# A decoder block on one core: two products of ones fewer at the start, and others moved behind the scores

**Profiler page.** One profiled execution on the slowest core, in us unless ns is written; L12 is line 12 of the kernel. 1 busy time (PEld: TensorE's weight loads), 2 busy tenths in 40 slices (PEclk: granted clock), 3 DMA queues, 4 the chain that ended last, 5 costly groups with the idle time before them and its releaser, 6 DMA issues. The chain is left out here.

```text
span 462.8 us, 13001 instructions
## 1 busy us (share of the span) xinstructions
PE 395.7 (86%) x4865; PEld 293.2 (63%) x4865; DVE 347.8 (75%) x1648; ACT 192.1 (42%) x368; POOL 129.6 (28%) x160
## 2 busy tenths in 40 slices
PE   8999999988699999999997446977969696978776
PEld 3477777765257667675776123867658575767766
DVE  3799999984434445353656899999999999999560
ACT  1465555573634434342564205242432625242420
POOL 1222222260000000000000154664928284573500
PEclk9999999998889999999999557597876969695787
DMA  8990000021569999999200000000000000000000
GB/s 250 424 414 15 0 0 0 1 93 32 234 213 389 428 405 420 430 420 421 112 2 0 0 1 3 4 11 4 13 1 2 12 1 11 1 12 4 11 4 12
DMA packets 9042, 55.66 MB, mean 120 GB/s; under 512 B 788, under 2 KB 4372, under 8 KB 4628
## 3 DMA queue, kind: packets, MB, share of 16 engines
q1 hardware_dynamic: 8852, 54.46, 29.6%
q10 hardware_dynamic: 144, 0.59, 0.4%
HBM read 54.14 MB, written 0.92 MB: 119 GB/s over the span
## 5 line engine op out<-in xcount | busy, mean ns | idle before, releaser
L1265 PE MATMUL PS<-b_hi,AR 128*128 128x16 f16 x896 | 54.8, 192 | 18.5 <-DVE AR L934 18.5
L1265 PEld LDWEIGHTS PS<-b_hi,AR 128*128 128x128 f16 x896 | 54.1, 107 | 21.6 <-DVE AR L934 21.6
L766 DVE TENSOR_REDUCE max<-PS 128x1 f32<-128x1500 f32 x16 | 27.5, 1721 | 43.9 <-PE PS L1132 43.9
L1266 PE MATMUL PS<-b_lo,AR 128*128 128x16 f16 x896 | 54.8, 192 | 0.0
L1266 PEld LDWEIGHTS PS<-b_lo,AR 128*128 128x128 f16 x896 | 54.2, 107 | 0.0
L346 POOL TENSOR_TENSOR xn<-xn,cexp 128x1280 f16<-128x1280 f16 x14 | 33.6, 2398 | 63.4 <-DVE cand L878 57.5
L331 POOL TENSOR_SCALAR idf<-idx 128x64 f32<-128x64 uint16 x14 | 3.5, 252 | 164.1 <-DVEq L894 163.9
L1155 PE MATMUL PS<-AR 125*64 125x128 f32 x768 | 45.5, 275 | 0.0
L1155 PEld LDWEIGHTS PS<-AR 125*64 125x64 f32 x768 | 41.4, 137 | 2.2 <-issue 0.2
L1235 PE MATMUL PS<-XT,KB 128*128 (+1 forms) x112 | 29.8, 413 | 11.6 <-ACT AR L588 11.3
L867 DVE FIND_INDEX8 idx<-val,PS 128x8 uint16<-128x32 f32 x224 | 37.7, 188 | 0.0
(11 more groups left out here) (143 smaller groups left out, 840.0 us busy)
## 6 DMA issues: line engine op xcount, KB each, us to landing
AR<-ctx SPq DMA_DIRECT2D x16, 1536.0 KB, 9.1
AR<-ctx_t SPq DMA_DIRECT2D x10, 1500.0 KB, 9.7
XT<-ctx_t SPq DMA_DIRECT2D x6, 1500.0 KB, 10.0
KB<-pack_b SPq DMA_DIRECT2D x1, 1280.0 KB, 28.3
XA<-pack_q SPq DMA_DIRECT2D x1, 1024.0 KB, 4.9
out<-res SPq DMA_DIRECT2D x7, 128.0 KB, 1.8
KA<-pack_a ACTq DMA_DIRECT2D x1, 578.0 KB, 4.6
XA<-x SPq DMA_DIRECT2D x2, 224.0 KB
```

Source lines behind the costliest of these rows:

```text
L766: ch.did(nc.vector.tensor_reduce(max2[:, :], PS[:, 0:NG, 0:TG * ROWS], AX.XY, ALU.max))
L1265: mm(o, pick_u[:, n, :], b_hi[:, :, n], start=True, stop=False)
L1266: last = mm(o, pick_u[:, n, :], b_lo[:, :, n], start=False, stop=True)
```

**Timings so far.**

- time, median of 3 runs: 463.76 us (463.26 to 465.18)
- the profiled execution's own time: 464.55 us
- its span in the profile: 462.8 us
- PE busy: 395.7 us (86%), x4865
- DVE busy: 347.8 us (75%), x1648
- ACT busy: 192.1 us (42%), x368
- POOL busy: 129.6 us (28%), x160
- mean granted TensorE clock: 0.867 of full speed

**Reference program.**

```python
x = x + attn(layernorm(x), w_qkv, w_proj, b_proj)
x = x + xattn(layernorm(x), ctx, ctx, wq, wk, wv, w_proj, b_proj)
x = x + ffn(layernorm(x), gamma, beta, w_q, keys_p, down, up)

# attn
q, k = rope(q), rope(k)
attn = softmax(einsum('bhqd,bhkd->bhqk', q, k) * scale)
out = einsum('bhqk,bhkd->bhqd', attn, v)
return out @ w_proj.T + b_proj
```

**Patch.** The first run of products of ones has five instead of seven. In step -1 two of them stay where they are (no scores are made in that step). In steps 0 and 1 two stand behind the second half of the scores, where they stood ahead of it. Their number in the steps is the same.

```diff
             pe.wait_ge(s["ground_done"], 1)
-            keep_busy(7)
+            keep_busy(5)
             pe.wait_ge(s["ka_in"], 16)
...
                 if within(p + 2):
                     turn_rows(p + 2, par)
-                if at(p, -1) or at(p, 0) or at(p, 1):
+                if at(p, -1):
                     keep_busy(2)
                 if within(p):
                     scores1(p, par, 1)
+                if at(p, 0) or at(p, 1):
+                    keep_busy(2)
                 if at(p, PAIRS):
                     turn_four(0)
```

**Estimate beforehand.** From 8 to 20 us TensorE and VectorE were taken to alternate, VectorE waiting behind unread products of ones. Savings of 1.7 + 0.8 = 2.5 us gave 463.8 - 2.5 = 461.3 us, range 459.6 to 463.6.

**After the run.** The edit hardly moved the run time (-0.43%).

The changed kernel takes 462.61 us (median of 15 executions, 461.51 to 464.25), the kernel before on the same chips 464.85 us (15 executions, 462.76 to 466.10). The ratio is 0.9957, with a 95% interval of 0.9940 to 0.9974: 2.0 us won (0.0043 x 464.85), between 1.2 and 2.8 us; the two medians lie 2.24 us apart. The profiled execution took 461.82 us, its span is 460.0 us.

A forecast was written before the change was run, and what follows sets the result against it.

The forecast's parts named there:

- the edge of half a per cent: Whole kernel: gain almost on the half-per-cent bound, 461.4 us; chances 0.50 faster, 0.43 same, 0.07 slower.
- The sum: Up to the softmax of step 0: 1.7 us from fewer first products plus 0.8 us from the move, 2.5 us.
- Nothing gives it back, and the loads shift along.: After the softmax of step 0: both engines nearly full, VectorE 18.70 and TensorE 19.36 of 20 us, so 2.5 us stays.
- a microsecond either way: Later stretches, where the granted clock moves between two levels: may add or take a microsecond.
- The moved products fill time in which TensorE waited for VectorE.: Steps 0 and 1: products of ones moved behind the scores fill TensorE's waits for VectorE; no separate size given.
- The way to slower: Early clock drop to 1.2 GHz: ten microseconds at half rate return the gain, add some 2 us; about 466 us, slower 0.07.

**Why the prediction was right, and where it was loose.**

**The main cause.** VectorE waited 2.9 us for TensorE in the first 19 us, while TensorE worked through products of ones; the change takes 2.33 us of these waits away (1.00, 0.52 and 0.81 us) and the lead is 2.44 us when the softmax of step 0 starts. The kernel became 0.43% faster, 2.0 us, with an interval of 1.2 to 2.8 us.

**The predicted time.** 461.3 us with a range of 459.6 to 463.6 held the measured 462.61 us. The gain of 2.5 us lies within the measured interval. Of the 1.3 us between 461.3 and 462.61 us, 1.1 come from the starting point: the kernel before had taken 463.76 us in three executions and took 464.85 us in the fifteen beside the changed kernel. The chances put the gain on the edge of half a per cent, 0.50 for more and 0.43 for less; at 0.43% it came out just short of it.

**The sum, 1.7 us for two products fewer at the start (four passes 0.43 us apart) and 0.8 us for the move behind the scores.** Right for the start of the softmax, where each part was measured alone. With five first products and nothing moved the softmax of step 0 led by 1.27 us, with the move alone by 0.84 us; the 0.81 us wait ahead of the softmax vanished with the move and stayed, at 0.80 us, without it. The first transpose started 1.6 us earlier, not 1.7, since the rows are normalised only then. In the whole time neither part alone was clear of the noise (0.9993, 0.9976 to 1.0009, and 0.9985, 0.9967 to 1.0003); only both together were. And this term has no single value: the first passes of ones run at half rate until a moment that differs between executions, so the seven products ended at 10.36 us in one trace and at 9.87 us in another of a kernel with the same start. Four traces with the old start have the softmax of step 0 at 17.99 to 18.59 us, five with the new one at 15.98 to 16.44 us: 2.3 us apart on average. That the first pair of traces gave 2.44 us, so close to the 2.5 us forecast, is in part luck.

**"Nothing gives it back, and the loads shift along."** True to the end of the self-attention: the lead is 2.48 us at the softmax of step 14 and 2.50 us in a second trace. Behind it this was the loose step. There TensorE idles for stretches of 1.4 to 2.0 us, the granted clock falls to 1.2 GHz (0.50 in the windows), and when it falls or rises against the work differs between executions. The twelve products of the second cross-attention scores took 3.41 us in one trace of the changed kernel and 4.87 us in another, and the lead became 4.2 us in the one and 1.6 us in the other; one of them lost a further 1.26 us when the clock fell in the middle of the folded keys (2.85 us instead of 1.87). At the first top-8 of the feed-forward part the leads were 2.9 and 1.7 us. Two traces do not prove a mean, but they lie on either side of the measured 2.0 us. The prediction had allowed a microsecond either way and named the clock; it had taken the middle of it to be zero. Over all executions on record, 27 of the changed kernel and 111 of the kernel before, the means are 462.55 and 464.45 us: 1.9 us, give or take 0.3, against 2.3 us at the softmax of step 0. Whether the later stretches give back a few tenths on average is not settled. That the clock alone does not make the difference is borne out by executions of equal mean granted clock: at 0.863 the changed kernel takes 462.07 us and the kernel before 463.61, at 0.856 it is 463.34 and 465.29 us (means).

**"The moved products fill time in which TensorE waited for VectorE."** Right. The 0.96 us that TensorE had waited for VectorE ahead of the scores of step 1 is gone, and VectorE has no wait for TensorE from 14 to 24 us. The timeline of TensorE, the first row before, the second after the change:

```profile
20.84 0.61 PE L1024 MATMUL PS<-AR 32*64 32x224 f32 x8 [0.96 <-DVE AR L709]
...
18.44 0.61 PE L1024 MATMUL PS<-AR 32*64 32x224 f32 x8
```

**The way to slower, an early fall of the granted clock.** The forecast had priced it at about 466 us. It did not come in the changed kernel, whose 27 executions all lie below 464.3 us, but the danger is real: with the products of the steps taken out altogether, four of thirteen executions took 468.0 to 475.3 us, and in the trace of the longest the granted clock stood at 0.50 from 11.3 us until past 50 us and the softmax of step 14 came 12.75 us later than in the first trace of that kernel. Without the first five products the projections of pair 0 took 2.08 us instead of 1.16, and the kernel took 465.61 us. So both sets of ones earn their place: the first in the median time, those of the steps as a guard, since the quick executions without them (461.0 us) are no slower than those of the changed kernel (461.5 us). The change kept all but two of them and moved two pairs out of VectorE's way.

**What it points to.** Two products of ones in each of two later idle stretches, ahead of the last transposed rows and ahead of the last queries, brought the second scores to 2.73 us and the changed kernel to 459.10 us, 0.9901 of the kernel before. With one product more ahead of each of two transposes at the end of the self-attention it took 458.54 us, 0.9861 (0.9843 to 0.9879), the best version here. Where the last 0.4% come from was not shown.

**What to carry to other kernels.**

Work whose only use is to keep TensorE at its full rate belongs behind the product that another engine waits for, in the time in which TensorE waits itself; there it cost nothing that the traces show, while ahead of it the 1.88 us of ones made VectorE wait 0.81 us. Measure its worth by taking it out in several executions, not in one: here the products of the steps showed no worth in the first trace taken without them, and up to 12.75 us in the second. Follow a lead through the trace by the starts of one engine's instructions; it shows the stage where a gain changes, which the total hides.

**What the runs showed that was not expected.**

**The rate of the first passes changes at different moments, and the clock column misses it.** Weight loads of the first products in the changed kernel, and its windows there:

```profile
4.19 0.33 PEld L977 LDWEIGHTS PS<-x 128*128 128x128 f32 x1 [0.52 <-issue]
4.78 0.19 PEld L977 LDWEIGHTS PS<-x 128*128 128x128 f32 x1 [0.26 <-issue]
5.21 0.19 PEld L977 LDWEIGHTS PS<-x 128*128 128x128 f32 x1 [0.24 <-issue]
```

```profile
2.00:4.00 2.00, 2.00 (x3) 0.67 (x2) 0.00 (x0) 0.46 (x1) 0.09 (x2) 1.00 0.76 267
5.00:7.00 2.00, 2.00 (x6) 0.76 (x4) 0.33 (x2) 0.00 (x0) 0.00 (x0) 1.00 1.05 240
```

The loads go from 0.85 us apart (at 2.48, 3.34 and 4.19 us) to 0.43 us, here at about 4.8 us, in the kernel before at about 6.8 us, and with five first products and nothing moved at about 7.6 us. The granted clock reads 1.00 in both windows, so at the very start the spacing of the passes has to be read, not that column. The Trainium skill (TensorE: Matmul & The Clock Gate, "What's actually happening") says that the clock gate keeps its own time and does not begin anew with a kernel, so that the moment of the change depends on where the first matmul falls, and gives half a microsecond either way. The traces bear out that the moment varies, with the first matmul at 1.46 us in each; they differ on its size, with 2.8 us between these three. The same page of the Trainium skill ("Seeing it yourself") warns that recorded clock events are not always to be trusted. The first window above, with three passes in 2 us at a clock of 1.00, fits that.

**A low clock can last while TensorE is full.** In the execution of 475.25 us without the products in the steps, TensorE was busy in all of the 30 us from 20 to 50 us at a granted clock of 0.50. The clock fell at about 11.3 us, and the idle times ahead of that were 1.89 us, behind the first products, and 0.43 us. In the first trace of the same kernel (461.38 us) they were 0.20 and 0.43 us, then 0.99 and 1.72 us, and the clock stayed at 1.00 up to 30 us. What kept it low was not found out.
